# A decoder layer in float32: a new layout in memory for the staged position scores of self-attention

### What does this kernel compute?

```python
def _relative_shift(emb):
    b, h, l1, l2 = emb.shape
    padded = jnp.concatenate([jnp.zeros((b, h, l1, 1), emb.dtype), emb], axis=-1)
    padded = padded.reshape(b, h, l2 + 1, l1)
    return padded[:, :, 1:, :].reshape(b, h, l1, l2)
...
AC = jnp.einsum('bihd,bjhd->bhij', q + u, k)
BD = jnp.einsum('bihd,jhd->bhij', q + v, p)
BD = _relative_shift(BD)
attn = jax.nn.softmax((AC + BD) / math.sqrt(d), axis=-1)
out = jnp.einsum('bhij,bjhd->bihd', attn, val).reshape(b, s, d)
```

### What does the change do?

Before, a head's 512 rows lie in one contiguous piece of 1,050,624 bytes. After, they lie in 32 runs of 16 rows (the rows of four partitions), the runs 35,008 bytes apart. Since the shifted reading of a run goes on into the row that follows it, each run's first row is also written behind the last row of the run before: a second DMA for each head, with 32 pieces of 2,052 bytes, on the same queue and the same semaphore. So the semaphore's counts are doubled. The reading begins in each run where it did, and its start moves on by 34,944 bytes from run to run.

```diff
+RUNS = 32
+RUN_ROWS = S // RUNS
+RUN_PITCH = 8752
...
-        padded = nc.dram_tensor("bd_rows", (3, 4, S * ROW), F32).ap()
+        flat = nc.dram_tensor("bd_rows", (3, 4, (RUNS + 1) * RUN_PITCH), F32).ap()
+        padded = flat.rearrange("i h (g w) -> i h g w", g=RUNS + 1)
...
         def rows(h):
 
-            return padded[h // 4 % 3, h % 4, :].rearrange("(p c) -> p c", c=QB * ROW)
+            return padded[h // 4 % 3, h % 4, 1:RUNS + 1, 0:RUN_ROWS * ROW].rearrange("g (p c) -> g p c", c=QB * ROW)
+
+        def next_rows(h):
+
+            return padded[h // 4 % 3, h % 4, 0:RUNS, RUN_ROWS * ROW:RUN_ROWS * ROW + ROW]
 
         def shifted(h):
 
-            return padded[h // 4 % 3, h % 4, S:S + S * S].rearrange("(p c) -> p c", c=QB * S)
+            skew = RUN_PITCH - RUN_ROWS
+            return flat[h // 4 % 3, h % 4, RUN_PITCH + S:RUN_PITCH + S + RUNS * skew].rearrange("(g w) -> g w", g=RUNS)[
+                :, 0:RUN_ROWS * S].rearrange("g (p c) -> g p c", c=QB * S)
...
                     sp.dma_start(rows(h), staged[:, h % 4, :, :].rearrange("p r j -> p (r j)")
                                  ).then_inc(w_land[h % 4], 16)
+                    sp.dma_start(next_rows(h), staged[0::P // RUNS, h % 4, 0, :]).then_inc(w_land[h % 4], 16)
...
                     if r == 0 and it:
-                        act.wait_ge(w_land[2 * hp], 16 * it)
-                        act.wait_ge(w_land[2 * hp + 1], 16 * it)
+                        act.wait_ge(w_land[2 * hp], 32 * it)
+                        act.wait_ge(w_land[2 * hp + 1], 32 * it)
...
                 def read(h):
-                    act.wait_ge(w_land[h % 4], 16 * (h // 4 + 1))
+                    act.wait_ge(w_land[h % 4], 32 * (h // 4 + 1))
```

More of the change, by code:

```diff
@@ L465, in row_pair @@
                     if r == 1 and it:
-                        v.wait_ge(w_land[2 * hp], 16 * it)
-                        v.wait_ge(w_land[2 * hp + 1], 16 * it)
+                        v.wait_ge(w_land[2 * hp], 32 * it)
+                        v.wait_ge(w_land[2 * hp + 1], 32 * it)
                     v.tensor_copy(staged[:, 2 * hp:2 * hp + 2, r, 1:ROW], bank).then_inc(s_row_early, 1)
```

### What does the profiler show before the change?

The page is one execution under the profiler, slowest core; times in us unless marked ns, Lnnn a source line. Parts: engine busy times, 40 slices in busy tenths (PEclk is TensorE's granted clock), DMA queues, the critical chain, the costliest instruction groups (busy, mean ns, idle before and its releaser), DMA issues. The chain is left out here.

```text
span 815.4 us, 16512 instructions
## 1 busy us (share of the span) xinstructions
PE 704.9 (86%) x5740; PEld 515.6 (63%) x5740; DVE 608.1 (75%) x1487; ACT 561.2 (69%) x868; POOL 347.3 (43%) x350
## 2 busy tenths in 40 slices
PE   5437899989999899898999949799979999999993
PEld 3114566656666566665667734588866888888882
DVE  6415777767777677766778778888577888888887
ACT  4334677677767668676766536799838888888882
POOL 0304667656675566656677851321500222112200
PEclk9756999999999999999999988899969999999997
DMA  3499999999999999999899220000000100000001
GB/s 113 128 225 381 316 280 366 318 323 359 315 345 339 312 329 287 366 295 347 247 358 356 84 79 0 1 2 0 2 1 0 27 27 26 26 26 24 2 1 51
DMA packets 31057, 144.34 MB, mean 177 GB/s; under 512 B 4827, under 2 KB 12303, under 8 KB 14607
## 3 DMA queue, kind: packets, MB, share of 16 engines
q1 hardware_dynamic: 20671, 75.31, 29.2%
q10 hardware_dynamic: 10320, 68.16, 25.1%
HBM read 75.17 MB, written 68.29 MB: 176 GB/s over the span
## 5 line engine op out<-in xcount | busy, mean ns | idle before, releaser
L353 POOL TENSOR_SCALAR neg<-neg,nmax 128x512 f32<-128x512 f32 x128 | 214.8, 1678 | 167.4 <-DVE nmax L478 164.5
L478 DVE CUSTOM_DVE_ANT_0 neg<-psum,bd 128x512 f32<-128x512 f32 x256 | 175.3, 689 | 112.9 <-PE psum L562 100.2
L405 ACT ACTIVATE staged<-psum 128x1024 f32<-128x1024 f32 x121 | 124.6, 1030 | 118.3 <-DMA bd_rows<-staged 74.3
L412 ACT ACTIVATE probT<-psum 128x512 f32<-128x512 f32 x256 | 149.7, 601 | 27.3 <-PE psum L570 25.6
L570 PE MATMUL psum<-ident,neg 128*128 128x128 f32 x1024 | 156.5, 276 | 2.3 <-POOL neg L353 1.0
L570 PEld LDWEIGHTS psum<-ident,neg 128*128 128x128 f32 x1024 | 127.9, 142 | 35.8 <-issue 15.9
L562 PE MATMUL psum<-ksz,qus 128*128 128x512 f32 x256 | 142.5, 557 | 9.0 <-DVE nmax L478 9.0
L1247 DVE TENSOR_TENSOR hl<-hf,hh 128x512 fp32r<-128x512 f32 x128 | 93.0, 758 | 22.1 <-ACT hh L1203 22.0
L1199 ACT ACTIVATE hf<-psum,b 128x512 f32<-128x512 f32 x128 | 88.5, 691 | 22.9 <-PE psum L1342 13.6
L550 PE MATMUL psum<-pos,qvs 32*128 32x512 f32 x256 | 66.3, 530 | 35.6 <-ACT staged L405 29.5
L1203 ACT ACTIVATE hh<-psum,b 128x512 fp32r<-128x512 f32 x128 | 87.5, 684 | 0.0
(11 more groups left out here) (169 smaller groups left out, 1178.5 us busy)
## 6 DMA issues: line engine op xcount, KB each, us to landing
bd_rows<-staged SPq DMA_DIRECT2D x64, 1026.0 KB, 13.0
bd<-bd_rows ACTq DMA_DIRECT2D x64, 1024.0 KB, 13.3
w<-in_w SPq DMA_DIRECT2D x16, 256.0 KB, 3.1
out<-final SPq DMA_DIRECT2D x4, 256.0 KB, 2.0
wst<-in_wst SPq DMA_DIRECT2D x1, 520.0 KB, 6.6
xr<-in_x ACTq DMA_DIRECT2D x2, 256.0 KB, 4.3
xr<-in_x SPq DMA_DIRECT2D x2, 256.0 KB, 4.0
pick<-in_pick SPq DMA_DIRECT2D x1, 512.0 KB, 3.8
```

What stands on the lines that cost most here:

```text
L353: pool.tensor_scalar(neg[:, n % NEGS, :], neg[:, n % NEGS, :], nmax[:, n % NEGS:n % NEGS + 1], None, ALU.subtract).then_inc(s_sub, 1)
L405: act.activation(staged[:, 2 * hp:2 * hp + 2, r, 1:ROW], psD, ACT.Copy).then_inc(s_row, 1)
L412: act.activation(probT[:, blk % 2, n % 4, :, :], psT[n % 2].rearrange("p (j i) -> p j i", j=QB), ACT.Exp, scale=-1.0).then_inc(s_exp, 1)
L478: v.tensor_tensor_reduce(neg[:, n % NEGS, :], psA[n % 2], bd[:, h % RING, n % QB, :], -SCALE, HUGE, ALU.add, ALU.min, nmax[:, n % NEGS:n % ...
```

### How long did it take before?

| | |
|---|---|
| median of 3 runs | 815.9 us (815.47 to 817.78) |
| the profiled execution, its own time | 817.33 us |
| span of its trace | 815.4 us |
| PE / DVE / ACT / POOL busy, share of the span | 86% / 75% / 69% / 43% |
| DMA of the whole execution | 144.34 MB, 31057 packets |
| writes of `bd_rows` | 64 DMAs of 1026 KB, 13.0 us to landing |
| reads of `bd_rows` | 64 DMAs of 1024 KB, 13.3 us to landing |
| first and last write issued | 31.9 us, 431.2 us |
| first and last read issued | 50.9 us, 447.2 us |

### What did the forecast say?

The prediction took full DMA engines to bound the loop from 140 to 340 us. With the added 4.2 MB counted, 343 GB/s would save 10 us; it expected a little more, 13 us, so 803 us, between 783 and 833 us.

### What happened to the run time?

The edit saved 4.1% of the run time.

The changed kernel takes 781.92 us (median of 4, 781.69 to 782.9), the kernel before, in the same comparison, 816.84 us (815.47 to 820.27): ratio 0.9592, 95% interval 0.9555 to 0.9629.

What follows compares the result with a forecast made beforehand.

Steps and rivals of the forecast that it cites:

- only writes: Stretch of the loop without reads, where the prediction read 281 GB/s, against 324 mid-loop and 400 near the end.
- a quarter of the lost rate: In the loop, DMA rate regained from 324 towards 400 GB/s: 343 GB/s, traffic needing 404 us, 10 us less.
- this bound: TensorE, at 92% of a loop of about 400 us, would bound next, capping the saving near 30 us.
- the full queue: DMA queue from 140 to 340 us, shares 1.00 and 0.99; the added 4.2 MB would cost 13 us there.

### Why was the prediction wrong?

- **The main cause.** The DMA moved faster because the pieces of memory of different heads no longer lie 1,050,624 bytes (1 MiB and 2 KiB) apart. With that distance alone lengthened to the changed kernel's 1,155,264 bytes, rows contiguous and no second write, the kernel took 782.68 us in one execution, against 807.03 to 818.58 us for the kernel before on the same chip; the change as a whole takes 781.92 us, 34.9 us less than the kernel before it was compared with. With the old distance inside a tensor twice as large it took 820.31 us, ratio 0.9995 (0.9957 to 1.0034) to the kernel before. With 4,096 bytes added to the distance it took 793.55 us on that chip, ratio 0.9652 (0.9589 to 0.9714); with 2,099,200 bytes, 783.48 us. The pitch of the runs, which the change was made for, isn't needed for the gain. The forecast named the right direction (faster) by luck: the gain came from a side effect of the longer layout.

- **The step that failed.** The prediction took it that the 16 streams of one DMA, nearly 64 KB apart, meet in the same parts of memory, and called this unproven. The runs speak against it twice. With the rows of a head contiguous as before, so with exactly those streams, and only the distance between the heads lengthened, the DMA moved 363 GB/s from 240 to 340 us where the kernel before moved 324, and the time was 782.68 us. With a run pitch of 65,600 bytes, whose streams leave the same remainders by 64 KB as the old layout's, the kernel took 782.31 us (one execution each). The trace before held a hint: the first write of the loop, with those streams, moved at 426 GB/s, and the rate fell only inside the second head's write, to 244 GB/s from 37 to 46 us, with no read on the queues. The prediction used the mean over that start, 281 GB/s, and read it as the rate of "only writes"; the mean had hidden a fast part and a slow one. The Trainium skill (DMA: Bandwidth & Descriptors, "Latency and other measured facts") reports slow copies at row pitches that are large powers of two, which it puts down, as an unverified inference, to streams in step meeting in the same channels, and it advises to pad the pitch by a few KiB or to lay tiles out contiguously. Its rates are for the pitch of rows inside one tile, at 512 KiB and more, and not for the distance between buffers. For that distance the padding helped in part here (4 KiB more won 26.8 of some 38 us), and laying out contiguously did not: heads that touched each other, rows contiguous, were the slow case.

- **The size.** The prediction counted on a quarter of the lost rate, 343 GB/s, and 13 us; no row stood behind the quarter. The DMA came to move 370 GB/s in the loop, and that isn't its limit: with the small write made twice it moved 382 GB/s in the same time. So the limit passed to TensorE, 98.9 us busy of 100 where it was 90 to 92, and the time from issue to landing fell from 13 or 14 us to 5 or 6 us. The prediction knew this bound, and put the saving there at 30 us at most. That was too little as well: the loop ran from 32 to 470 us, 438 us and not about 400, and at 98.9 busy for 91.2 (the mean of the two stages from 140 to 340 us) the same TensorE work takes 404 us by estimate, 34 us less. The loop ended 38.2 us earlier by the trace. Its first part gained more than the estimate allows: from 40 to 140 us TensorE was busy 76.1 us before and 86.1 us after, and its mean granted clock, a mix of its two levels (1.2 and 2.4 GHz), was 0.81 and 0.87 of the full one. In the stages behind the loop 2.4 us were lost again.

- **What the change added.** The second write of each head was priced at 13 us, since all of it would lie in the full queue. It had no price that could be measured in the changed kernel: with this write made twice the kernel took 783.68 us (781.4 to 784.78), against 781.92 us (781.69 to 782.9). The prediction had priced it in a queue that the change itself emptied. It does have a price where the DMA stays near its limit: on contiguous rows at the new distance, 791.37 us with the second write and 782.68 us without, one execution each, and there the copies into the staging tile waited 15.0 us of 240 for it.

- **What the runs themselves do.** At the new distance a write lands 9.6 us after its issue with contiguous rows (240 to 340 us), and 4.9 us with runs. So the runs give the DMA headroom, and the second write that they need uses part of it. The time of the kernel shows no difference, 781.92 us with runs and second write, 782.68 us (one execution) with neither; at pieces 2,099,200 bytes apart it was 782.01 and 783.48 us.

- **What stays open.** Why 1 MiB and 2 KiB is a bad distance, and 2 MiB and 2 KiB a good one, no run shows; the traces show the rates and not where in memory the packets meet. A longer distance also moves the address at which each piece begins, so the runs cannot tell the distance between two pieces from the place of each. That it takes two DMAs in flight is argued too and not shown: the rate first fell when the first head's write had ended and the second's alone was moving. Whether two writes, or a write and a read, meet in the middle of the loop was not separated either; at its start writes alone are enough. Whether the runs would have cured the old distance by themselves can't be tried as they are: 32 runs of 35,008 bytes are longer than 1,050,624 bytes.

### What carries over to other kernels?

Where DMA engines are full at a rate below the best that the same packets reach elsewhere in the trace, look at how far apart the buffers lie that are used one after another, not only at the pitch inside one of them; several buffers of 1 MiB and a little, laid end to end, were the slow case here, and a longer distance between them is a one-line experiment that changes neither traffic nor order. Read rates in slices before you name a mechanism: a mean over a fast and a slow part hides both. And check how many whole packets a slice holds before you take its rate as a speed. Last, price an added transfer in the state that the change leaves behind, not in the one that it removes.

### What did the hardware show that was not expected?

The same writes ran at 426 GB/s (32.7 to 36.4 us) and at 244 GB/s (37 to 46 us) within the first 14 us of one loop, and the queue's share of the 16 DMA engines read 103.4% and 100.5%: a full share says that packets are under way, not that they move at full speed. The kernel with the bad distance also varied more, from one chip to another (medians of 799.55 to 819.27 us) and within one, from 790.66 to 802.39 us over 7 executions on one chip and from 807.03 to 818.58 us over 7 on another, where the changed kernel stayed within 781.69 to 782.9 us over 4. The Trainium skill (DMA: Bandwidth & Descriptors, "Bandwidth") gives 425 GB/s for 16 MB moved from memory to the core with the neighbouring core idle; the fast stretch here, in the other direction, agrees with 426 GB/s.
